# Two residual additions of the last batch: from products with the identity on TensorE to VectorE

## What was changed

In the last batch alone: TensorE leaves out the product with the identity in FILM_OUT and in DOWN. For FILM_OUT, VectorE in place of ScalarE takes the bank to SBUF: one copy of the scale half, one addition of `xl` to the shift half. For DOWN, VectorE adds `xt` to the bank and writes `xt`; ScalarE then makes its copy with the row sum from `xt` in SBUF, in place. The other seven batches are as before.

```diff
-ACT_FILM_OUT = ((44.5, 45.8, 45.9, 48.7), (32.9, 32.9, 33.3, 33.3))
+ACT_FILM_OUT = ((44.5, 45.8, 45.9, 48.7),)
+DVE_FILM_OUT = (26, 26, 26, 26)
+DVE_DOWN = (56, 60.3, 60.6, 60.6)
...
# ScalarE
-                    for i in range(4):
-                        yield at + ACT_FILM_OUT[b == B - 1][i]
-                        on.wait_ge(*q_run("post", b, FILM_OUT + i))
-                        copy(big[:, i, :], q_bank("post", b, FILM_OUT + i)).then_inc(q_sem("post", b, FILM_OUT + i), 1)
+                    if b < B - 1:
+                        for i in range(4):
+                            ...the same three lines, indented
...
                     for i in range(4):
                         yield at + ACT_DOWN[b == B - 1][i]
+                        if b < B - 1:
+                            on.wait_ge(*q_run("post", b, DOWN + i))
+                            sum_of(xt[:, i, :], q_bank("post", b, DOWN + i)[:, 0:256], st_post[1], i).then_inc(q_sem("post", b, DOWN + i), 1)
+                        else:
+                            on.wait_ge(*q_done("post", b, DOWN + i))
+                            own.then_inc(sum_of(xt[:, i, :], xt[:, i, :], st_post[1], i))
# VectorE
+                    if b == B - 1:
+                        for i in range(4):
+                            yield at + DVE_FILM_OUT[i]
+                            on.wait_ge(*q_run("post", b, FILM_OUT + i))
+                            bank = q_bank("post", b, FILM_OUT + i)
+                            vec.tensor_copy(big[:, i, 0:256], bank[:, 0:256])
+                            TT(big[:, i, 256:512], bank[:, 256:512], xl[:, i, :], ALU.add).then_inc(q_sem("post", b, FILM_OUT + i), 1)
                     yield at + DVE_MOMENTS[b == B - 1][0]
                     on.wait_ge(s.g_fo, n + 4)
                     moments(st_post[0], xt, s.v_mv)
+                    if b == B - 1:
+                        for i in range(4):
+                            yield at + DVE_DOWN[i]
+                            on.wait_ge(*q_run("post", b, DOWN + i))
+                            on.wait_ge(s.g_b2, n + i + 1)
+                            TT(xt[:, i, :], q_bank("post", b, DOWN + i)[:, 0:256], xt[:, i, :], ALU.add).then_inc(q_sem("post", b, DOWN + i), 1)
# TensorE
-                        bank, _ = film(b, FILM_OUT + i, i, 1)
-                        pe.matmul(bank[:, 256:512], ident, xl[:, i, :], start=False, stop=True).then_inc(s.p_q, 1)
+                        bank, ins = film(b, FILM_OUT + i, i, 1, b == B - 1)
+                        if b < B - 1:
+                            ins = pe.matmul(bank[:, 256:512], ident, xl[:, i, :], start=False, stop=True)
+                        ins.then_inc(s.p_q, 1)
...
-                            on.wait_ge(s.g_b2, 4 * b + i + 1)
-                            pe.matmul(q_bank("post", b, DOWN + i)[:, 0:256], ident, xt[:, i, :], start=False, stop=True).then_inc(s.p_q, 1)
+                            if b < B - 1:
+                                on.wait_ge(s.g_b2, 4 * b + i + 1)
+                                ins = pe.matmul(q_bank("post", b, DOWN + i)[:, 0:256], ident, xt[:, i, :], start=False, stop=True)
+                            ins.then_inc(s.p_q, 1)
```

More of the change, by code:

```diff
@@ L1244, in post @@
                         copy(qs[i], q_bank("post", b, INV + i)).then_inc(q_sem("post", b, INV + i), 1)
-                    for i in range(4):
-                        yield at + ACT_FILM_OUT[b == B - 1][i]
-                        on.wait_ge(*q_run("post", b, FILM_OUT + i))
-                        copy(big[:, i, :], q_bank("post", b, FILM_OUT + i)).then_inc(q_sem("post", b, FILM_OUT + i), 1)
+                    if b < B - 1:
+                        for i in range(4):
+                            yield at + ACT_FILM_OUT[b == B - 1][i]
+                            on.wait_ge(*q_run("post", b, FILM_OUT + i))
+                            copy(big[:, i, :], q_bank("post", b, FILM_OUT + i)).then_inc(q_sem("post", b, FILM_OUT + i), 1)
                     yield at + ACT_ROOT[b == B - 1][0]
@@ L1268, in post @@
                         yield at + ACT_DOWN[b == B - 1][i]
-                        on.wait_ge(*q_run("post", b, DOWN + i))
-                        sum_of(xt[:, i, :], q_bank("post", b, DOWN + i)[:, 0:256], st_post[1], i).then_inc(q_sem("post", b, DOWN + i), 1)
+                        if b < B - 1:
[4 more added lines that the diff above has]
+                            own.then_inc(sum_of(xt[:, i, :], xt[:, i, :], st_post[1], i))
                     for i in range(4):
@@ L1884, in post, with film @@
             def post():
-                def film(b, use, i, half):
+                def film(b, use, i, half, last):
                     on.wait_ge(*q_free("post", b, use))
@@ L1889, in film @@
                     return bank, pe.matmul(bank, a2[0:65, i * 128:(i + 1) * 128], wvf2[0:65, half * 512:(half + 1) * 512],
-                                           start=False, stop=half == 0)
+                                           start=False, stop=last)
                 for b in range(B):
@@ L1903, in post @@
                         on.wait_ge(s.v_ones, 2)
-                        film(b, FILM_IN + i, i, 0)[1].then_inc(s.p_q, 1)
+                        film(b, FILM_IN + i, i, 0, True)[1].then_inc(s.p_q, 1)
                     for j in range(4):
@@ L1955, in post @@
                             for k in range(8):
-                                pe.matmul(q_bank("post", b, DOWN + i)[:, 0:256], big[:, k, i * 128:(i + 1) * 128], w2[:, k, :], start=k == 0, stop=False)
-                            on.wait_ge(s.g_b2, 4 * b + i + 1)
-                            pe.matmul(q_bank("post", b, DOWN + i)[:, 0:256], ident, xt[:, i, :], start=False, stop=True).then_inc(s.p_q, 1)
+                                ins = pe.matmul(q_bank("post", b, DOWN + i)[:, 0:256], big[:, k, i * 128:(i + 1) * 128], w2[:, k, :],
+                                                start=k == 0, stop=k == 7 and b == B - 1)
+                            if b < B - 1:
+                                on.wait_ge(s.g_b2, 4 * b + i + 1)
+                                ins = pe.matmul(q_bank("post", b, DOWN + i)[:, 0:256], ident, xt[:, i, :], start=False, stop=True)
+                            ins.then_inc(s.p_q, 1)
                     yield at + POST_AT[b == B - 1][GATE]
```

## What the kernel has to compute

```python
scale_out, shift_out = jnp.split(c_t @ W_film_out + b_film_out, 2, axis=-1)
y = y * (1.0 + mod_gate * scale_out) + mod_gate * shift_out
xt = x_text + y
h = layernorm(xt, g_ffn, b_ffn)
h = jax.nn.gelu(h @ W1 + b1, approximate=False) @ W2 + b2
xt = xt + h
return layernorm(xt, g_norm_out, b_norm_out)
```

## The kernel as it stood

| | |
|---|---|
| time, median of 3 runs | 1799.95 us (1797.78 to 1802.52) |
| the profiled execution: time, span | 1802.43 us, 1800.6 us |
| VectorE busy | 1479.8 us (82%) |
| TensorE busy | 1417.2 us (79%) |
| GpSimd busy | 1195.7 us (66%) |
| ScalarE busy | 1111.5 us (62%) |
| mean granted TensorE clock | 0.865 of full |

### One profiled run, no edit

How to read it: one execution, slowest core, us unless ns; L and a number is a source line. 1 busy time by engine, 2 the same in 40 slices (tenths; PEclk the granted TensorE clock), 3 DMA queues, 4 the chain that set the end, 5 groups by cost and what they waited for, 6 DMA issues and landing times.

```text
span 1800.6 us, 20796 instructions
## 1 busy us (share of the span) xinstructions
PE 1417.2 (79%) x6267; PEld 989.0 (55%) x6267; DVE 1479.8 (82%) x2090; ACT 1111.5 (62%) x2366; POOL 1195.7 (66%) x1341
## 2 busy tenths in 40 slices
PE   6566758768876987689878978897888778887896
PEld 3233445445544554457565646564656465655796
DVE  7999999998999999989998999899999994102222
ACT  3689844866485648555976588658864775133342
POOL 1499838577857785687678957895689667615132
PEclk7676668888887988789998989898989888997999
DMA  7200111012001210223222322232223210753232
GB/s 211 62 4 3 37 43 57 24 33 68 7 24 45 57 23 10 51 55 97 84 62 64 95 73 56 63 101 76 53 57 68 88 52 16 236 159 109 59 51 26
DMA packets 97218, 115.15 MB, mean 64 GB/s; under 512 B 17840, under 2 KB 74168, under 8 KB 96964
## 3 DMA queue, kind: packets, MB, share of 16 engines
q1 hardware_dynamic: 85348, 100.32, 19.1%
q0 software_dynamic: 11760, 13.52, 4.9%
HBM read 75.48 MB, written 19.58 MB: 53 GB/s over the span
## 4 chain that ended last, share of the span: by engine, by line
DVE 54%; PE 16%; POOL 10%; issue 10%; ACT 7%; DMA 1%; SPq 1%; POOLq 0%; DVEq 0%; ACTq 0%
DVE R L1415 19%; DVE ZB L1418 15%; DVE ZB L1411 7%; DVE R L1407 6%; PE PS L2058 2%; DVE R L1372 2%; PE PS L1947 2%; ACT ZB L1005 2%; POOL ZB L729 2%; ACT R L1011 1%; POOL R L908 1%; PE PS L2068 1%; PE PS L1966 1%; PE PS L2031 1%; POOL ZB L731 1%
## 5 line engine op out<-in xcount | busy, mean ns | idle before, releaser
L1415 DVE MAX8 R<-ZB 128x8 f32<-128x1024 f32 x384 | 471.3, 1227 | 12.2
L1418 DVE MATCH_REPLACE8 ZB<-R,ZB 128x1024 f32<-128x1024 f32 x384 | 464.1, 1209 | 0.0
L1008 ACT ACTIVATE R<-PS 128x512 f32<-128x512 f32 (+6 forms) x412 | 181.5, 469 | 188.3 <-PE PS L2039 29.4
L729 POOL TENSOR_TENSOR ZB<-ZB 128x1024 f32<-128x1024 f32 x96 | 231.5, 2411 | 96.0 <-ACT ZB L1005 92.2
L731 POOL TENSOR_TENSOR ZB<-ZB 128x1024 f32<-128x1024 f32 x96 | 226.4, 2358 | 7.5
L1005 ACT ACTIVATE R<-R 128x32 f32<-128x32 f32 (+4 forms) x356 | 96.4, 275 | 184.9 <-DVE R L1415 159.8
L1407 DVE MAX8 R<-PS 128x8 f32<-128x1024 f32 x128 | 156.2, 1221 | 1.6 <-PE PS L1700 1.6
L1411 DVE MATCH_REPLACE8 ZB<-R,PS 128x1024 f32<-128x1024 f32 x128 | 155.5, 1215 | 0.0
L1011 ACT ACTIVATE R<-R 128x1 f32<-128x1 f32 (+1 forms) x384 | 140.7, 391 | 20.9 <-POOL R L716 16.0
L1005 ACT ACTIVATE ZB<-ZB,R 128x1024 f32<-128x1024 f32 x128 | 146.2, 1142 | 0.3 <-DVE ZB L1418 0.2
L1005 ACT ACTIVATE ZB<-PS,R 128x1024 f32<-128x1024 f32 x128 | 142.5, 1114 | 4.2
(11 more groups left out here) (244 smaller groups left out, 3056.0 us busy)
## 6 DMA issues: line engine op xcount, KB each, us to landing
ZR<-ZR SPq DMA_DIRECT2D x96, 128.0 KB
ZB<-in_L_ffn_rt_gate SPq DMA_DIRECT2D x21, 512.0 KB, 4.3
ZB<-in_L_ffn_rt_up SPq DMA_DIRECT2D x21, 512.0 KB, 5.1
ZB<-in_L_ffn_rt_down SPq DMA_DIRECT2D x21, 512.0 KB, 6.3
R<-in_x SPq DMA_DIRECT2D x16, 512.0 KB, 5.0
ZB<-in_ctx SPq DMA_DIRECT2D x8, 768.0 KB, 5.1
R<-xs_d SPq DMA_DIRECT2D x39, 128.5 KB, 2.1
out<-R SPq DMA_DIRECT2D x32, 128.0 KB, 1.7
```

The lines of the kernel that those rows point to most:

```text
L729: pool.tensor_tensor(e, e, w, ALU.subtract).then_inc(s.g_att, 1)
L1008: return act.activation(o, i, ACT.Copy, **k)
L1415: vec.max(ml[:, 8 * r:8 * r + 8], w).then_inc(s.v_tk, 1)
L1418: vec.match_replace(w, ml[:, 8 * r:8 * r + 8], w, NEG).then_inc(s.v_tk, 1)
```

## A guess before measuring

TensorE was taken to set the pace of FILM_OUT and DOWN in the last batch, running alone after attention. 1.5 + 1.25 = 2.75 us off 1799.95 us gave 1797.2 us, range 1794.0 to 1800.6 us.

## Measured

About level: a run takes 0.17% less time than it did.

The changed kernel takes 1797.10 us (median of 21 runs, 1794.19 to 1801.51), the one before 1799.95 us (21 runs, 1796.89 to 1804.46). The ratio is 0.9983 with a 95% interval of 0.9977 to 0.9990, so 1.8 to 4.1 us are gained, 2.85 us between the medians.

The account below looks back on a forecast made before the run.

Parts of the forecast that it names:

- The two terms: Last batch: moments about 1.5 us earlier through FILM_OUT, and net 1.25 us less in DOWN, 2.75 us in sum.
- what was said of the rest of the run: Routing, expert weights' transfers and all else behind the edited steps shift with them; nothing fixed in time lies behind.
- TensorE sets the pace of both steps: FILM_OUT and DOWN, last batch: TensorE sets the pace, what follows waits for the fourth tile; identity products 0.43 us per tile.
- FILM_OUT, 1.5 us forecast: Four products, 1.72 us, leave TensorE; VectorE's copy and addition, 0.8 us, replace ScalarE's 0.6 us copy; moments about 1.5 us earlier.
- GpSimd's pair per tile: In FILM_OUT, GpSimd's two instructions per tile stay shorter than TensorE's new pace; no size given.
- DOWN, 1.25 us forecast: Four products, 1.72 us, go; VectorE's addition, 0.42 us plus some 0.05 hand-over, comes ahead of ScalarE's copy; net 1.25 us.
- The tile of routed tokens behind FILM_OUT: The tile product behind FILM_OUT, which waited for ScalarE's copies, starts some 2 us earlier and won't hold the chain.
- What follows shifts with it: Routing and the expert weights' transfers are released by the edited steps and shift with them, the full 2.75 us.
- The clock, the forecast's way to 1801.2 us: TensorE idles more in layer-norm stretches; a further stretch at half speed for longer costs 4 us; no separate chance given.

## Afterwards

### Why the prediction was right

Forecast were 1797.2 us from 1799.95 us, by the way of 1.5 us in FILM_OUT and 1.25 us in DOWN; measured were 1797.10 us, a ratio of 0.9983 (0.9977 to 0.9990). The two terms held; what was said of the rest of the run held only to about a microsecond, and that the sum came out at 0.1 us from the measured median is in part luck.

The FILM_OUT stretch runs here from the start of the inverse-transform products ahead of it to VectorE's first moments (18.06 us before), the DOWN stretch from the first down product to ScalarE's first square for the spread (16.69 us before). The main cause of the gain is that eight small products with the identity, 0.43 us each, left TensorE at places where TensorE set the pace of the last batch and no attention ran beside it. They take 3.45 us away, 0.57 us of it go back to the longer hand-overs, and 2.88 us stay.

**TensorE sets the pace of both steps.** The prediction took this from the chain of waits. It was shown from both sides: with the products left out the two stretches are 1.57 and 1.31 us shorter, and with four more of them per tile 6.92 and 6.91 us longer, which is 16 times 0.43 us each. Nothing hid them.

**FILM_OUT, 1.5 us forecast, 1.57 measured.** Four products of 0.43 us go. VectorE's copy and addition take 0.43 and 0.42 us, forecast as 0.8 together; they overlap and start 0.34 us apart, so that the pair takes 0.76 us where ScalarE took 0.60. GpSimd starts 0.84 us after VectorE's copy of the last tile began; before, it was 0.68 us after ScalarE's copy began (at 1573.29 us): 0.16 us.

```profile
1573.97 0.73 POOL L839 TENSOR_TENSOR R<-R 128x256 f32<-128x256 f32 x1 [0.62 <-ACT R L1008]
```

With the products kept and only the engines exchanged the stretch was 0.16 us longer, the same term by itself. The page "VectorE: DVE Perf Modes" of the Trainium skill, section "The TRN2 errata — SBUF-src ops pay a fixed extra latency per instruction", gives an fp32 addition of two tensors as (N + 151)/0.96 ns, by an estimate from it 424 ns for N = 256. The trace agrees: 0.42 us, here with one operand in PSUM.

That GpSimd's pair per tile would stay shorter than TensorE's new pace held as well, narrowly: the pair takes 1.53 us of the 1.72 us between two tiles, and GpSimd waits 0.19 us ahead of each but the first.

**DOWN, 1.25 us forecast, 1.31 measured.** Four products go, 1.73 us; the addition comes ahead of ScalarE's copy with 0.43 us and 0.03 us of hand-over. ScalarE's step from there to the mean is even 0.05 us shorter than when it read PSUM (0.54 against 0.59 us). With the products kept the stretch grew by 0.41 us, the same term.

**The tile of routed tokens behind FILM_OUT.** The prediction said that its products start some 2 us earlier and would not hold the chain. They start 14.79 us after the inverse-transform products in place of 16.79, so 2.00 us earlier, behind ScalarE's small copy alone. The chain of the changed kernel does not pass through them: it goes through the moments, at 16.49 us, and the norm behind them.

**What follows shifts with it, to about a microsecond.** Routing, the transfers of expert weights and the last stage were said to have nothing that stands fixed in time. Up to the last stage of routed tokens the chain has the same links: the expert weights' transfer took 4.61 us on it after and 4.50 us before, the wait of GpSimd's queue for ScalarE's late copy 23.36 and 23.38 us. The last stage does not end in the same way. Its first products on the chain and the end of the chain, before:

```profile
1716.91 1.99 PE PS L2068 x8
...
1783.20 1.74 PE PS L2068 x8
```

and after:

```profile
1708.00 1.99 PE PS L2093 x8
...
1777.78 3.49 DMA out<-R
...
1782.03 1.55 POOL out L985
```

Before, the chain runs on TensorE up to these last eight products, and two writes to the output (at 1785.66 and 1790.20 us) follow them. After, it leaves TensorE earlier and runs through the last seven writes, some 4.5 us apart, each of which waits for the one ahead of it. From its first products to the end the stage took 84.4 and 84.6 us in the two traces of the changed kernel and 83.7 us in both of before, so 0.7 to 1.0 us came back there. That the edit causes it is not shown: with FILM_OUT or DOWN alone changed the stage took 83.5 and 83.4 us, with the engines' work exchanged and the products kept 84.8 us.

**The clock, the forecast's way to 1801.2 us.** It was said that more idle time of TensorE could cost 4 us, if a further stretch such as the up products fell to the lower level. Nothing of that size came. The idle time behind DOWN grew from 4.94 to 5.36 us, and the 32 products behind it took 6.04 and 6.18 us in the two traces of the changed kernel against 5.88 and 5.44 us before (granted clock 0.61, 0.60, 0.63 and 0.69 of the full 2.4 GHz, so in part at the lower level, 1.2 GHz), where 32 such products take 3.81 us at a granted clock of 1.00. The longer idle time alone does not make that: with the engines' work exchanged and the products kept it was 5.36 us too, and they took 5.42 us. The up products, 32 of 512 columns, took 15.6 and 15.7 us in the changed kernel and 16.6 and 15.9 us before. The shared expert's first eight products of 512 columns went the other way, in the chain of before and of after:

```profile
1653.32 6.48 PE PS L2004 x8
```

```profile
1647.22 4.83 PE PS L2029 x8
```

At the full level eight of them take 3.5 us, by 8.71 us for the 20 that follow; here the granted clock was 0.55 and 0.74. That is 1.65 us of the 8.2 us between the two profiled executions. The page "TensorE: Matmul & The Clock Gate" of the Trainium skill, Part 1, says that the number of slow products at a rise of the clock varies between executions of one kernel. The second traces agree in kind: 5.25 us for the changed kernel, 6.38 us for the one before.

**What stays open.** Both traces of the changed kernel have the last 179 us, from ScalarE's squares on, 1.3 to 1.9 us shorter than both traces of before. The difference lies ahead of the last stage: from the squares to its first products it is 94.5 and 94.2 us against 97.1 and 96.5 us. It may be more than chance. Five groups of TensorE's products on the chain there, 80 products in all, run partly at the lower level. In the three traces of kernels with DOWN's identity products left out they took 20.1, 19.7 and 19.9 us together, in the four with these products in place, one per tile as before, 21.1 to 22.1 us, and with five per tile 19.3 us. So in these traces their time goes with what TensorE did in DOWN, though not simply with more or fewer products; that the edit sets it is not shown, since it was not tried to shift the whole by a known delay. The times leave room for such a gain: a second comparison of the changed kernel gave 2.3 to 5.8 us. They don't follow it either: the kernel with FILM_OUT alone changed was measured 1.8 to 5.6 us faster, above the 1.56 us of its stretch, and single runs of before spread over 9 us. So 2.88 us are located, as much as the 2.85 us between the medians; a further gain through the clock is neither shown nor excluded.

### What to carry to other kernels

An instruction is worth its full duration where its engine sets the pace of a step that runs alone, even if another engine has to take the work over with a longer instruction, as long as every other engine's work per tile stays below the new pace (in FILM_OUT GpSimd had 0.19 us of 1.72 us left). Count the products that leave and subtract only what the last tile's hand-over grows by. For changes of a tenth of a per cent compare stretches between marks that both traces have: here they repeat to 0.01 us, while whole executions of one kernel differ by 9 us. Look first at the stretch ahead of the first edited instruction: here two traces of one kernel differed by 3.51 us in it, more than the whole effect. And compare how the chain ends, as a stage that no edit touches can end on another engine's work.

### What the runs showed of the hardware

- VectorE's instructions on 128x256 that read PSUM start 0.34 us apart while each lasts 0.42 or 0.43 us; a copy and an addition with a second operand in SBUF cost the same.
- ScalarE's copy of 128x256 with a row sum lasts 0.42 us from SBUF and 0.39 us from PSUM, yet the instruction behind the read of that sum starts earlier with the source in SBUF, 0.54 against 0.59 us after the copy's start.
- The same 32 products of 128x128 took 5.42 us and 6.18 us after the same idle time of TensorE, 5.36 us, in two kernels of which the first has one identity product more per tile ahead of it: the length of the idle time alone does not set how long they take.
- The stretch up to the inverse-transform products, some 1555 us of the same instructions, took 1554.49 and 1558.00 us in two executions of one kernel.
